# A top-1 Switch FFN as the last stage: every token through all four experts, changed to sorted tokens in slots of one expert

**Trace summary.** The page is one execution under the profiler, slowest core; times in us unless marked ns, Lnnn a source line. Parts: engine busy times, 40 slices in busy tenths (PEclk is TensorE's granted clock), DMA queues, the critical chain, the costliest instruction groups (busy, mean ns, idle before and its releaser), DMA issues. The chain is left out here.

```text
span 877.7 us, 16596 instructions
## 1 busy us (share of the span) xinstructions
PE 725.9 (83%) x5860; PEld 538.1 (61%) x5861; DVE 512.6 (58%) x1265; ACT 421.9 (48%) x919; POOL 298.2 (34%) x396
## 2 busy tenths in 40 slices
PE   1754899769993247999799999999879998899998
PEld 1754889547773134677556666666547776577676
DVE  5745665699863857988145555554478883222221
ACT  2231555267882004787544545453346786333432
POOL 4403333468752656875200000000067763000000
PEclk9875899989997558999889999999977999799999
DMA  3582000000000000000000000000000000000000
GB/s 89 167 246 73 1 1 0 1 1 2 3 1 1 0 0 1 2 2 1 2 1 1 1 1 1 0 0 1 1 1 1 3 2 1 1 13 1 12 12 13
DMA packets 13921, 14.52 MB, mean 17 GB/s; under 512 B 2009, under 2 KB 9755, under 8 KB 13851
## 3 DMA queue, kind: packets, MB, share of 16 engines
q1 hardware_dynamic: 13566, 13.61, 5.4%
q10 hardware_dynamic: 288, 0.02, 0.0%
HBM read 12.53 MB, written 1.09 MB: 16 GB/s over the span
## 5 line engine op out<-in xcount | busy, mean ns | idle before, releaser
L697 POOL TENSOR_TENSOR at_exps<-at_exps,at_rtotal 128x1232 f32<-128x1232 f32 x48 | 107.9, 2248 | 69.2 <-DVE at_rtotal L752 68.8
L771 ACT ACTIVATE at_pT<-banks 77x512 f32<-77x512 f32 x192 | 103.9, 590 | 31.6 <-PE banks L826 31.6
L826 PE MATMUL banks<-ident,at_exps 128*77 128x128 f32 x768 | 108.3, 286 | 6.8 <-ACT at_pT L771 6.1
L826 PEld LDWEIGHTS banks<-ident,at_exps 128*77 128x77 f32 x768 | 87.6, 152 | 33.7 <-issue 26.0
L1374 DVE SCALAR_TENSOR_TENSOR gf_u<-banks,hid_cols,gf_h 128x512 f32<-128x512 f32 x64 | 48.0, 750 | 83.8 <-ACT gf_h L1451 83.8
L1451 ACT ACTIVATE gf_h<-banks,hid_cols 128x512 f32<-128x512 f32 x64 | 43.9, 687 | 88.0 <-PE banks L1505 88.0
L738 DVE TENSOR_REDUCE at_mx<-banks 128x16 f32<-128x1232 f32 x48 | 68.7, 1432 | 28.8 <-PE banks L899 28.5
L1676 ACT ACTIVATE sf_hidden<-banks,hid_cols 128x512 f32<-128x512 f32 x64 | 44.0, 687 | 71.1 <-PE banks L1713 70.5
L744 DVE TENSOR_TENSOR at_exps<-banks,at_mx 128x616 f32<-128x616 f32 x96 | 72.2, 794 | 1.6
L1639 DVE SCALAR_TENSOR_TENSOR x_res<-banks,sf_hit,x_res 128x128 f32<-128x128 f32 (+1 forms) x64 | 18.0, 344 | 89.8 <-PE banks L1723 89.8
L751 DVE TENSOR_REDUCE at_total<-at_exps 128x16 f32<-128x1232 f32 x48 | 68.4, 1426 | 2.6 <-ACT at_exps L806 2.6
(11 more groups left out here) (303 smaller groups left out, 1321.7 us busy)
## 6 DMA issues: line engine op xcount, KB each, us to landing
L_W<-in_L_ffn_W SPq DMA_DIRECT2D x1, 2048.0 KB, 10.1
L_W<-in_L_ffn_W SPq DMA_DIRECT2D x2, 1024.0 KB, 8.2
L_We<-in_L_ffn_We SPq DMA_DIRECT2D x1, 1024.0 KB, 7.4
out<-x_res SPq DMA_DIRECT2D x4, 256.0 KB, 2.3
ctx_rows<-in_ctx SPq DMA_DIRECT2D x1, 616.0 KB
raw_qkv<-in_L_xcond_Wq SPq DMA_DIRECT2D x3, 64.0 KB, 1.9
raw_qkv<-in_L_xcond_Wk SPq DMA_DIRECT2D x3, 64.0 KB, 1.9
raw_qkv<-in_L_xcond_Wv SPq DMA_DIRECT2D x3, 64.0 KB, 2.0
```

The costliest lines, as they stand in the source:

```text
L697: p_.tensor_tensor(e[:, :, :], e[:, :, :], spread(rtotal[n % 2][:, :], 2, S), ALU.mult).then_inc(probs_ready, 1)
L771: s.activation(pT[:, Q4 * k:Q4 * k + Q4, :], b_pT[k % 2][0:S, :], ACT.Copy).then_inc(pT_ready, 1)
L826: last = m_.transpose(b_pT[k % 2][0:S, T * i:T * i + T], exps[n % EB][:, Q4 * k + i, :], r.ident[:, :])
```

**Starting point.**

| What | Value |
|---|---|
| time, median of 3 runs | 878.59 us (878.16 to 880.13) |
| profiled execution: its own time | 879.39 us |
| profiled execution: span, mean granted TensorE clock | 877.7 us, 0.909 |
| TensorE busy / VectorE / ScalarE / GpSimd, of the span | 83% / 58% / 48% / 34% |
| first and last instruction of the Switch FFN | 744.4 us, near 875 us; its last store is issued at 875.0 us |

**Computes.**

```python
def _L3_ffn_ref(x, Wr, br, We1, be1, We2, be2):
    NUM_EXPERTS = 4
    logits = jnp.einsum('blh,he->ble', x, Wr) + br
    top_expert = jnp.argmax(logits, axis=-1)
    mask = jax.nn.one_hot(top_expert, NUM_EXPERTS, dtype=x.dtype)
    out = jnp.zeros_like(x)
    for e in range(NUM_EXPERTS):
        h1 = jax.nn.relu(jnp.einsum('blh,hf->blf', x, We1[e]) + be1[e])
        oe = jnp.einsum('blf,fh->blh', h1, We2[e]) + be2[e]
        out = out + mask[..., e:e + 1] * oe
    return out
...
x = x + _L3_ffn_ref(_layernorm(x, axis=-1), L3_ffn_Wr, ...)   # the last layer; x is the result
```

**Patch.** The Switch FFN no longer works in groups with all experts. It normalizes all 16 tiles, stores x and the normalized rows to an internal DRAM table (one entry per token: 128 normalized values and 128 of x), computes all logits and picks each token's expert. A new class `Dispatch` sorts the tokens by expert on chip: running counts by bfloat16 matmuls with a triangle of ones, each expert's start rounded up to a whole slot of 128 rows, each token's place, and the inverse table (slot row to token) by 16 matmuls of one-hot matrices. Then 19 slots are worked through, enough for any distribution of 2048 tokens over four experts. For each slot GpSimd gathers 128 rows by an indirect DMA, TensorE transposes them and runs one expert alone, VectorE copies that expert's first weights into a double buffer and adds x, and GpSimd scatters the sums to the output by a second indirect DMA; rows of a slot that hold no token are left out by the bounds check. TensorE, ScalarE and VectorE each read the slot's expert number from SBUF into a register. Gathers run up to four slots ahead, `total` has two buffers. The loops over slots are unrolled. Some constants are made on GpSimd in an earlier stage.

```diff
+class Dispatch:
...
+        self.run, self.start = sb("run", [T, 2, E + 4]), sb("start", [T, E])
+        self.where, self.places = sb("where", [T, NB, E]), sb("places", [T, K, NB, E])
+        self.pos, self.pos_i = sb("pos", [T, A]), sb("pos_i", [T, A], I32)
+        self.slot_i, self.slot, self.row = sb("slot_i", [T, A], I32), sb("slot", [T, A]), sb("row", [T, A])
+        self.row_hot = sb("row_hot", [T, A, 128], BF16)
+        self.slot_hot, self.value = sb("slot_hot", [T, A, slots], BF16), sb("value", [T, A, 2, slots], BF16)
+        self.later, self.expert_f, self.expert = sb("later", [T, slots, E]), sb("expert_f", [T, slots]), sb("expert", [T, slots], I32)
+        self.token, self.empty = sb("token", [128, slots]), sb("empty", [128, slots])
+        self.source, self.target = sb("source", [128, slots], I32), sb("target", [128, slots], I32)
...
+    def clear(self, v):
+        v.memset(self.taken[:, NB:NB + 1, :], 0.0)
+        return v.memset(self.run[:, :, :], 0.0)
+    def count(self, m, b_rank):
+        E = self.E
+        out = b_rank[:, 0:(NB + 1) * E].rearrange("p (b e) -> p b e", e=E)
+        m.matmul(out, self.r.earlier[:, :], self.taken[:, :, :], start=True, stop=False, skip_group_check=True)
+        for b in range(NB):
+            last = m.matmul(out[:, b + 1:NB + 1, :], self.r.ones_rows[:, :], spread(self.taken[:, b, :], 1, NB - b),
+                            start=False, stop=(b == NB - 1), skip_group_check=True)
+        return last
+    def take_starts(self, v, link, b_rank):
+        E, run = self.E, self.run
+        total = b_rank[:, NB * E:(NB + 1) * E]
+        link(v.tensor_tensor(self.over[:, :, :], spread(total, 2, NB), spread(self.r.tile_rows[:, :], 1, E), ALU.is_gt))
+        link(v.tensor_reduce(run[:, 0, 4:4 + E], self.over[:, :, :], AX, ALU.add))
+        now, step = 0, 1
+        link(v.tensor_copy(self.tiles[:, :], run[:, 0, 4:4 + E]))
+        while step < E:
+            link(v.tensor_tensor(run[:, 1 - now, 4:4 + E], run[:, now, 4:4 + E], run[:, now, 4 - step:4 + E - step], ALU.add))
+            now, step = 1 - now, 2 * step
+        return v.tensor_tensor(self.start[:, :], run[:, now, 4:4 + E], self.tiles[:, :], ALU.subtract)
+    def take_places(self, v, link, b_rank):
+        E, K = self.E, self.K
+        rank = b_rank[:, 0:NB * E].rearrange("p (b e) -> p b e", e=E)
+        link(v.scalar_tensor_tensor(self.where[:, :, :], spread(self.start[:, :], 1, NB), 128.0, rank, ALU.mult, ALU.add))
+        link(v.tensor_tensor(self.places[:, :, :, :], self.hit[:, :, :, :], spread(self.where[:, :, :], 1, K), ALU.mult))
+        link(v.tensor_reduce(self.pos[:, :].rearrange("p (k b) -> p k b", k=K), self.places[:, :, :, :], AX, ALU.add))
+        link(v.tensor_copy(self.pos_i[:, :], self.pos[:, :]))
+        link(v.tensor_scalar(self.slot_i[:, :], self.pos_i[:, :], 7, None, ALU.logical_shift_right))
+        link(v.tensor_copy(self.slot[:, :], self.slot_i[:, :]))
+        return v.scalar_tensor_tensor(self.row[:, :], self.slot[:, :], -128.0, self.pos[:, :], ALU.mult, ALU.add)
+    def mark_rows(self, v, lo, hi):
+        return v.tensor_tensor(self.row_hot[:, lo:hi, :], spread(self.row[:, lo:hi], 2, 128), spread(self.r.iota128[:, :], 1, hi - lo), ALU.is_equal)
+    def mark_slots(self, v, link):
+        A, n = NB * self.K, self.slots
+        link(v.tensor_tensor(self.slot_hot[:, :, :], spread(self.slot[:, :], 2, n), spread(self.r.iota128[:, 0:n], 1, A), ALU.is_equal))
+        v.tensor_scalar(self.value[:, :, 0, :], self.slot_hot[:, :, :], self.r.lane[:, 0:1], None, ALU.mult)
+        return v.tensor_tensor(self.value[:, :, 1, :], self.slot_hot[:, :, :], spread(self.r.code[:, 0:A], 2, n), ALU.mult)
+    def invert(self, m, b_table):
+        out = b_table[:, 0:2 * self.slots].rearrange("p (c s) -> p c s", c=2)
+        for a in range(NB * self.K):
+            last = m.matmul(out, self.row_hot[:, a, :], self.value[:, a, :, :], start=(a == 0), stop=(a == NB * self.K - 1))
+        return last
+    def take_experts(self, v, link):
+        E, n = self.E, self.slots
+        link(v.tensor_tensor(self.later[:, :, 1:E], spread(self.r.iota128[:, 0:n], 2, E - 1), spread(self.start[:, 1:E], 1, n), ALU.is_ge))
+        link(v.tensor_reduce(self.expert_f[:, :], self.later[:, :, 1:E], AX, ALU.add))
+        return v.tensor_copy(self.expert[:, :], self.expert_f[:, :])
 
...
@@ -505,6 +595,17 @@
                 pool.wait_ge(w_loaded, 16 * 12)
                 for L in range(3):
                     g_.tensor_copy(raw.wo_perm[:, L, :, :, :], raw.wo[:, L, :].rearrange("p (g j e) -> p j g e", g=4, j=4))
+                link = order.link
+                link(g_.memset(r.earlier[:, :], 1.0))
+                g_.affine_select(out=r.earlier[:, :], in_=r.earlier[:, :], compare_op=ALU.is_gt, fill=0.0, base=0,
+                                 pattern=[[1, 128]], channel_multiplier=-1)
+                link(g_.iota(r.count_i[:, :], [[1, 128]], base=0, channel_multiplier=0))
+                link(g_.tensor_copy(r.iota128[:, :], r.count_i[:, :]))
+                g_.tensor_scalar(r.tile_rows[:, :], r.iota128[:, 0:NB], 128.0, None, ALU.mult)
+                for k in range(2):
+                    g_.tensor_scalar(r.code[:, NB * k:NB * k + NB], r.iota128[:, 0:NB], 1.0 + 32.0 * k, None, ALU.add)
+                link(g_.iota(r.count_i[:, 0:1], [[0, 1]], base=0, channel_multiplier=1))
+                g_.tensor_copy(r.lane[:, :], r.count_i[:, 0:1])
...
+        SLOTS = (NB * T + E * 127) // 128
+        DEPTH = 4
+        norm = Norm(nc, ctx, "sf_norm", G, r, buffers=NG)
+        sort = Dispatch(nc, ctx, "sf_sort", r, E, 1, SLOTS)
+        xn, xnT = sb("xn", [T, NB, D]), several(2, "xnT", [D, G, T])
+        logits = sb("logits", [T, NB, 8])
+        best, which, which_f = sb("best", [T, NB, 8]), sb("which", [T, NB, 8], U32), sb("which_f", [T, NB])
+        rows, rowsT = several(DEPTH, "rows", [T, 2, D]), several(2, "rowsT", [D, T])
+        w1, hidden = several(2, "w1_", [D, F0]), several(2, "hidden", [128, C, T])
+        total = several(2, "total", [T, D])
+        pool_rows = nc.dram_tensor("sf_pool_rows", (NB * T, 2, D), F32, kind="Internal").ap()
+        out_rows = out.rearrange("b t d -> (b t) d")
...
+        out_psum, total_ready = sem("out_psum"), sem("total_ready")
+        stored = [sem(f"stored{p}") for p in range(2)]
+        b_xnT, b_h, b_out = r.bank[0:2], r.bank[2:4], r.bank[4:6]
+        b_small, b_rank = r.bank[6], r.bank[7]
+        b_rowsT = r.bank[0:2]
+        b_table = r.bank[6]
...
         with nc.Block() as block:
             @block.sync
             def _(sp):
-                with sp.Fori(0, NG, 1) as g:
-                    sp.wait_ge(x_in, g * (E + 1) + E + 1)
-                    four = bass.ds(g * G, G)
-                    sp.dma_start(out[four, :, :].rearrange("b t d -> t b d"), r.x[:, four, :]).then_inc(stored, 16)
-                sp.wait_ge(stored, 16 * NG)
+                xs = pool_rows.rearrange("(b t) c d -> t b c d", b=NB)
+                sp.dma_start(xs[:, :, 1, :], r.x[:, :, :]).then_inc(pooled, 16)
+                for i in range(NG):
+                    sp.wait_ge(xn_ready, i + 1)
+                    four = slice(i * G, i * G + G)
+                    sp.dma_start(xs[:, four, 0, :], xn[:, four, :]).then_inc(pooled, 16)
+                sp.wait_ge(pooled, 16 * (NG + 1))
 
             @block.gpsimd
             def _(pool):
-                with pool.Fori(0, NG, 1) as g:
-                    norm.take_rstd(pool, 0, g)
+                g_ = nc.gpsimd
+                for i in range(NG):
+                    norm.take_rstd(pool, i, i)
+                pool.wait_ge(pooled, 16 * (NG + 1))
+                pool.wait_ge(table_ready, 1)
+                def fetch(s):
+                    after(pool, total_ready, s - DEPTH + 1)
+                    g_.indirect_dma_start(rows[s % DEPTH][:, :, :].rearrange("p c d -> p (c d)"), None, pool_rows.rearrange("n c d -> n (c d)"),
+                                          bass.IndirectOffsetOnAxis(sort.source[:, s:s + 1], 0)).then_inc(fetched[s % DEPTH], 16)
+                for s in range(-DEPTH, SLOTS):
+                    if slot(s):
+                        pool.wait_ge(total_ready, s + 1)
+                        g_.indirect_dma_start(out_rows, bass.IndirectOffsetOnAxis(sort.target[:, s:s + 1], 0), total[s % 2][:, :], None,
+                                              bounds_check=NB * T - 1, oob_is_err=False).then_inc(stored[s % 2], 16)
+                    if slot(s + DEPTH):
+                        fetch(s + DEPTH)
+                for p in range(2):
+                    pool.wait_ge(stored[p], 16 * ((SLOTS + 1 - p) // 2))
 
...
             def _(dve):
                 v = nc.vector
                 order = Chain(nc.vector, order_s, sem("settled"))
                 link = order.link
+                sort.clear(v)
                 link(v.memset(logits[:, :, :], -3.0e38))
...
+                def moments(i):
```

(153 more changed lines are left out.)

**Outcome.** The kernel now needs 2.4% less time.

The changed kernel takes 857.39 us, median of four runs (855.5 to 860.04), against 878.38 us for the kernel before in the same series (878.01 to 880.13). The ratio is 0.9759, 95% interval 0.9729 to 0.979: faster by 2.4%, about 21 us. The profiled execution took 856.58 us, its span is 854.9 us.

What follows compares the result with a forecast made beforehand. TensorE was taken to bound the Switch FFN stage, and no longer to be the limit after the change. 744 us before it + 40 front + 60 slots + 4 last scatter = 848 us, 8 times in 10 between 824 and 877.

Steps and rivals of the forecast that it cites:

- The main cause: Switch FFN stage: TensorE bounds it, busy 124.4 of the last 134 us, nearly all with four experts for every token.
- The serial front: Before the slots: norms 10 us, logits 3, choice 6, sorting about 13, first gather 4, first slot 4; about 40 us.
- The pace of the slots: 18 periods after the first sum: 3.3 us each, 60 us; ScalarE 2 to 3 us, two GpSimd DMAs per slot.
- Indirect DMAs: GpSimd issues two per slot, estimated at 1.3 to 1.8 us each, with the stores' 2.3 us to landing as upper bound.
- TensorE's work for a slot: Ten matmuls of 0.12 us or smaller per slot; 19 slots need 22 us, about 40 at clock 0.55; no longer the limit.
- The tail: End of the kernel: the last scatter lands about 4 us after the slots' periods.
- The other side: Slots: register reads and indirect DMAs do not overlap, 5.5 us each, 99 us for 18, time about 888 us; slower 0.14.

**Why the prediction was right, and where its parts were not.**

The prediction was 848 us with a range of 824 to 877, and a chance of 0.83 of faster; measured were 857.39 us. The main cause is the one it named: the stage was bound by TensorE sending every token through four experts, and the change sends each slot through one. TensorE's busy time in the stage fell from 124.4 to 63.9 us. That this work set the time is shown by the old kernel with two of its four experts left out: 836.71 us (one run) instead of 880.55, 44 us for half the expert work, in a stage where VectorE's mixing waited 89.8 us for TensorE and ScalarE's activations 70.5 us. What the change gave back is a front of 40.1 us, 64.7 us of slots and a tail of 6.8 us, together 111.6 us in place of 133.3, so that 21 us of gain were left. That the time came within 10 us of the forecast is in part luck: the sum holds no term for how far gathers run ahead, and would have given the same 848 us for three, four or eight slots, where the kernel took 929.65 (one run), 857.39 and 834.65 us.

Part by part, against the profile of the changed kernel:

- **The serial front** (norms, logits, choice, sort, first gather, first slot) was put at 40 us, with the first sum near 785 us. It came at 783.4 us, 40.1 us after the stage's start at 743.3. The total was right, its parts were not: transposes and logits took 9.3 us at a clock of 0.50 where 3 were allowed for the logits, and the first slot 6.6 instead of 4, while the norms ahead of the transposes took 6.6 instead of 10, the choice 4.5 instead of 6, and counting, sorting and table 9.1 instead of 13.
- **The pace of the slots** was put at 3.3 us, as what ScalarE or GpSimd need. The size was near, 64.7 us for the 18 periods (783.4 to 848.1) instead of 60, but the reason was wrong: neither is busy for more than half of the 62 us of slots. The step that failed is that one engine's work per slot sets the pace. It is a loop: the sum of a slot lets GpSimd issue its scatter and, behind it, the gather of four slots later; the rows land, TensorE transposes them, and only behind that transpose come the outputs and the sum of two slots later. One turn took 7.33 us for two slots. With gathers eight slots ahead in place of four the kernel took 834.65 us (2.40 us a slot), with three ahead 929.65 us (one run; one turn a slot, 8.4 us on average), and with only the order of gather and scatter swapped on GpSimd 842.75 us (2.83 us a slot). GpSimd's DMAs are equal in number in all of these.
- **Indirect DMAs** were estimated at 1.3 to 1.8 us of GpSimd each. Issuing one took 1.0 us (0.98 and 1.01), with gaps of 0.30 us, so two take 2.6 us, the lower end of the estimate, where GpSimd never waits; issue to landing was 2.8 us for the gather and 2.3 us for the scatter. The Trainium skill, "DMA: Bandwidth & Descriptors", section "Anatomy of one DMA — SWDGE (gpsimd) path", gives about 2.0 us fixed and the bytes over 436 GB/s; an estimate from it is 2.3 us for a gather of 128 KB and 2.15 us for a scatter of 64 KB, so the trace is above it for the gather and near it for the scatter.
- **TensorE's work for a slot** was mis-sized: the row of the output matmuls, 59.7 us x512, was divided by 512, but the kernel has 256 of these matmuls (4 groups x 4 experts x 4 chunks x 4 tiles); each of these float32 matmuls stands as two rows. One costs 59.7/256 = 0.23 us. A slot holds eight such, a transpose and a bias; with gathers eight ahead, where the first sums wait for TensorE alone, these came to 2.0 us, so about 39 us for 19 slots and not 22. This did not enter the sum, but it means that TensorE is not far from the limit again: with gathers eight ahead it was busy for 37.7 of 44.5 us.
- **The tail** was put at 4 us and took 854.9 - 848.1 = 6.8 us. The last scatter starts at 849.2 us, 1.1 us behind the start of its sum, as in the turns of the loop, and lands 2.1 us later. The span ends 3.6 us behind that landing, with no instruction in the trace; what this time is stays open. In the kernel before only 0.4 us lie there. Another 1.7 us lie between span and time (854.9 and 856.58), which the sum left out.
- **The other side**, 5.5 us a slot by register reads and DMAs that do not overlap, did not come about at this depth. With gathers three ahead a slot took more than that, 8.4 us, but through the loop and not for that reason. The sign of this change hangs on that one constant.

**What to carry to other kernels.**

When work is fetched ahead, count how many items the latency is really spread over: the buffers, less those that an in-order engine consumes early. Here a transpose that ran two slots ahead of the outputs left two of four buffers; four more buffers were worth 23 us, one fewer cost 72 us. When a profile shows a stage in which no engine is busy throughout, follow the chain of waits once around, from an instruction to its next occurrence, and divide by the number of items that it advances. Count the instructions of a row against the loops of the source before dividing its busy time.

**What the runs showed of the hardware.**

- An indirect DMA of 128 rows kept GpSimd for 1.0 us, and started 0.8 us after the end of the sum that it waited for; two a slot, issued back to back with gaps of 0.30 us, took 2.6 us. The bar of such a DMA ends long before the rows are there (0.98 against 2.8 us). The Trainium skill says so too ("Perfetto Trace Analysis", section "DMA Instruction — SWDGE (GPSIMD)": the profiler's end is when the descriptors are written, not when the data has moved); the trace agrees.
- With gathers four ahead TensorE mostly stood idle for 0.42 to 0.47 us between a slot's transpose and the bias of the outputs, where it reads the expert number from SBUF into a register; with eight ahead the bias matmul overlaps the transpose. ScalarE and VectorE show holes of 0.44 to 0.48 us behind their reads in nearly every slot of both kernels. That the read is the cause follows from its place in the program; no run took it out.
- In these runs a TensorE that waited more also had a lower clock. In the slots it was busy 85% of the time at a clock of 1.00 with gathers eight ahead, 71% at 0.92 with four, and 51% at 0.62 with three. The same eight rows of output matmuls took 1.06 us in a turn at a clock of 1.00 (four ahead) and 1.93 us in one at 0.50 (three ahead): the slower loop made itself slower still, by 0.87 us in that turn.
